# Logic tower: the last turned units are gathered ahead of the remaining fields, and the adds of those begin two slots later

### What is the reference?

```python
# e: [512, 8, 1024], one embedding row per field; not_idx = [2, 3], and_pairs = [[0, 1], [2, 3]], or_pairs = [[4, 5]]
t  = tanh(relu(e[:, not_idx] @ Wn1 + bn1) @ Wn2 + bn2)
iv = e with the fields of not_idx replaced by t
and_out = relu(concat(iv[a], iv[b]) @ Wa1 + ba1) @ Wa2 + ba2      # for each AND pair
or_out  = relu(concat(iv[a], iv[b]) @ Wo1 + bo1) @ Wo2 + bo2      # for each OR pair
remaining = 1 - processed                                          # fields that are in no pair
z = (and_out.sum(1) + or_out.sum(1) + einsum('bfh,f->bh', iv, remaining)) / count
y = relu(relu(concat(z, dense_ctx) @ W_top1 + b_top1) @ W_top2 + b_top2) @ W_top3
```

### What was edited?

Of the 24 units the last six are turned one to three slots earlier (slots 51, 53, 54, 56, 57 and 59 in place of 52, 54, 56, 58, 60 and 62). On GpSimd all their gathers now stand ahead of the wait for slot 55, and the gathers of the remaining fields follow in one run. The adds of the remaining fields begin in slot 60 in place of 58, and so end in slot 75 in place of 73.

```diff
@@ -128,11 +128,11 @@
     HOME = {2: 2, 3: 3, 4: 4, 5: 5, 6: 3, 7: 5}
     UNITS = [(s, bt) for s in SLOT_ORDER for bt in range(BT)]
     TURNED = {s: BT * (n + 1) for n, s in enumerate(SLOT_ORDER)}
-    turn_at = dict(zip((5, 8, 11, 14, 17, 20, 23, 26, 28, 30, 31, 33, 35, 38, 41, 44, 48, 50, 52, 54, 56, 58, 60, 62),
+    turn_at = dict(zip((5, 8, 11, 14, 17, 20, 23, 26, 28, 30, 31, 33, 35, 38, 41, 44, 48, 50, 51, 53, 54, 56, 57, 59),
                        range(len(UNITS))))
 
 
-    REM_FIRST = 58
+    REM_FIRST = 60
     N_REM = NF * BT
 
     with ExitStack() as ctx:
@@ -448,18 +448,13 @@
                     add_to_plain(product_of(t + 2)[0], product_of(t + 2)[2])
                 if t + 2 in turn_at:
                     gather_quarters(turn_at[t + 2])
-            pool.wait_ge(used, pair(AND, 6, 3) + 1)
-            for bt in range(BT):
-                rem_gather(0, bt)
-            for t in range(W_OR, W_OR + 7):
+            for t in range(W_OR, W_OR + KT):
                 if t + 2 in turn_at:
                     gather_quarters(turn_at[t + 2])
-                if t >= REM_FIRST:
-                    for r in range((t - REM_FIRST) * 2, (t - REM_FIRST) * 2 + 2):
-                        if r + BT < N_REM:
-                            rem_gather((r + BT) // BT, r % BT)
-            for r in range((W_OR + 7 - REM_FIRST) * 2, N_REM - BT):
-                rem_gather((r + BT) // BT, r % BT)
+            pool.wait_ge(used, pair(AND, 6, 3) + 1)
+            for f in range(NF):
+                for bt in range(BT):
+                    rem_gather(f, bt)
             pool.wait_ge(turned, len(UNITS))
             pool.memset(dense_raw, 1.0).then_inc(tail_filled, 1)
             pool.memset(dense_w_raw, 0.0).then_inc(tail_filled, 1)
```

### What did one profiled run look like?

The page is one execution under the profiler, slowest core; times in us unless marked ns, Lnnn a source line. Parts: engine busy times, 40 slices in busy tenths (PEclk is TensorE's granted clock), DMA queues, the critical chain, the costliest instruction groups (busy, mean ns, idle before and its releaser), DMA issues.

```text
span 544.3 us, 6047 instructions
## 1 busy us (share of the span) xinstructions
PE 528.2 (97%) x2354; PEld 435.7 (80%) x2354; DVE 389.0 (71%) x364; ACT 233.6 (43%) x252; POOL 238.9 (44%) x191
## 2 busy tenths in 40 slices
PE   6799999999999999999999999898999999999997
PEld 6588888888888888888888888776888888888885
DVE  5476888785878797846867983698786985754742
ACT  2344756654557543535355444222322633222422
POOL 5228708148425885581644505787757220000000
PEclk9799999999999999999999999999999999999999
DMA  7967958468395886675644435488888796132200
GB/s 230 369 106 134 214 187 210 121 120 178 129 291 171 192 177 137 138 146 89 185 134 156 140 118 193 169 288 315 308 322 337 269 215 188 77 117 77 79 0 0
DMA packets 37983, 95.62 MB, mean 176 GB/s; under 512 B 4470, under 2 KB 5110, under 8 KB 37954
## 3 DMA queue, kind: packets, MB, share of 16 engines
q0 software_dynamic: 20416, 54.74, 39.3%
q1 hardware_dynamic: 17250, 40.40, 21.6%
q10 hardware_dynamic: 288, 0.09, 0.1%
HBM read 93.12 MB, written 2.10 MB: 175 GB/s over the span
## 4 chain that ended last, share of the span: by engine, by line
PE 88%; DVE 4%; DMA 3%; POOL 3%; issue 2%; ACT 0%; SPq 0%; DVEq 0%
PE mm L485 29%; PE mm L486 29%; PE mm L487 29%; POOL nat L401 2%; DMA fld<-table,field_rows_i 1%; DMA w_ring<-Wn 1%; POOL fld L401 1%; DVE w_lo L813 1%; DMA nat<-table,quarter_rows 1%; PE mm L496 1%; DVE fld L974 0%; DVE fld L872 0%; DVE acc L967 0%; PE mm L630 0%; DVE x_lo L824 0%
## 5 line engine op out<-in xcount | busy, mean ns | idle before, releaser
L485 PE MATMUL mm<-x_hi,w_hi 128*128 128x512 f32 x744 | 291.3, 392 | 7.9 <-DVE w_lo L813 4.6
L486 PE MATMUL mm<-x_lo,w_hi 128*128 128x512 f32 x744 | 290.5, 390 | 0.0
L487 PE MATMUL mm<-x_hi,w_lo 128*128 128x512 f32 x744 | 290.5, 390 | 0.0
L485 PEld LDWEIGHTS mm<-x_hi,w_hi 128*128 128x128 f32 x744 | 140.3, 189 | 39.0 <-DVE w_lo L813 5.8
L487 PEld LDWEIGHTS mm<-x_hi,w_lo 128*128 128x128 f32 x744 | 140.2, 188 | 29.4
L486 PEld LDWEIGHTS mm<-x_lo,w_hi 128*128 128x128 f32 x744 | 140.3, 189 | 28.9
L401 POOL DMA_INDIRECT nat<-table,quarter_rows x96 | 129.0, 1344 | 61.2 <-DVE fld L872 34.5
L650 ACT ACTIVATE w_hi<-w_ring 128x1024 fp32r<-128x1024 f32 x69 | 73.2, 1063 | 190.2 <-PE mm L487 187.0
L813 DVE TENSOR_TENSOR w_lo<-w_ring,w_hi 128x1024 fp32r<-128x1024 f32 x69 | 84.0, 1218 | 60.9 <-ACT w_hi L650 60.8
L401 POOL DMA_INDIRECT fld<-table,field_rows_i x32 | 49.8, 1557 | 39.9 <-PE mm L487 19.5
L872 DVE STREAM_TRANSPOSE fld<-nat 128x1024 f32<-128x1024 f32 x24 | 51.7, 2155 | 9.1 <-DMA nat<-table,quarter_rows 9.1
(11 more groups left out here) (111 smaller groups left out, 280.7 us busy)
## 6 DMA issues: line engine op xcount, KB each, us to landing
w_ring<-Wa SPq DMA_DIRECT2D x24, 512.0 KB, 3.8
w_ring<-Wo SPq DMA_DIRECT2D x24, 512.0 KB, 3.8
w_ring<-Wn SPq DMA_DIRECT2D x16, 512.0 KB, 4.5
w_sum<-Wn POOLq DMA_DIRECT2D x12, 512.0 KB, 5.8
w_sum<-Wa POOLq DMA_DIRECT2D x12, 512.0 KB, 5.9
w_ring<-Wt SPq DMA_DIRECT2D x5, 512.0 KB, 3.3
w_sum<-Wn SPq DMA_DIRECT2D x4, 512.0 KB, 7.6
w_ring<-Wn POOLq DMA_DIRECT2D x4, 512.0 KB, 8.6
```

The costliest lines, as they stand in the source:

```text
L485: pe.matmul(bank, wh, xh, start=first, stop=False, skip_group_check=True)
L486: pe.matmul(bank, wh, xl, start=False, stop=False, skip_group_check=True)
L487: return pe.matmul(bank, wl, xh, start=False, stop=last, skip_group_check=True)
```

### What were the times without the change?

| | |
|---|---|
| time, median of 3 runs | 547.51 us (544.17 to 548.06) |
| the profiled execution: time, span | 546.1 us, 544.3 us |
| PE busy | 528.2 us (97%) |
| DVE busy | 389.0 us (71%) |
| POOL busy | 238.9 us (44%) |
| ACT busy | 233.6 us (43%) |
| granted TensorE clock, mean | 0.994 |

### What happened to the run time?

The kernel now needs 0.85% less time.

| | before | changed |
|---|---|---|
| median | 547.86 us (544.07 to 550.18) | 543.02 us (540.54 to 546.71) |
| profiled execution: time, span | 546.1 us, 544.3 us | 542.23 us, 540.4 us |
| PE busy | 528.2 us (97%) | 527.5 us (98%) |
| DVE busy | 389.0 us (71%) | 388.4 us (72%) |
| POOL busy | 238.9 us (44%) | 244.0 us (45%) |

The ratio is 0.9915, with a 95% interval of 0.9893 to 0.9936: the kernel is 4.84 us faster by the medians, and 3.9 us by the spans of the two traces. Both are within 1%, as was forecast.

The account below looks back on a forecast made before the run. TensorE, busy 97% of the span, was taken as the bound, with VectorE up to two slots ahead. From a typical run near 547 us, -4.6 + 1.9 = -2.7 us gave 544.3 us, range 541.0 to 547.5.

Parts of the forecast that it names:

- What was removed: OR stage: gathers queued behind the wait for slot 55 idle VectorE 7.59 us; TensorE's 4.6 us of `w_lo` waits should go.
- the catching up: OR stage: VectorE recovering from its late unit, with adds in the same slots, costs TensorE 4.6 us in three `w_lo` waits.
- What was given back: Mix stage: VectorE stands some 11 us for the reloaded sum; the ninth slot's tile is ready about 1.9 us late.
- The sum of the prediction: Whole kernel: -4.6 us in the OR stage plus 1.9 us in the mix stage, -2.7 us.
- The way to slower: Mix stage: reload takes 5 us longer among weight loads, stall exceeds the gain, time near 549 us; over 1% slower 0.05.

### Why was the prediction right?

**The main cause.** The kernel became 4.84 us faster (ratio 0.9915, 0.9893 to 0.9936) because three stalls of TensorE in the OR stage (slots 56 to 71; a slot is one weight tile with its 24 matmuls) went. They came from quarter gathers that stood in GpSimd's queue behind row gathers that had to wait for slot 55: with the four quarter gathers of one unit moved ahead of that wait and nothing else, the OR stage shrank from 89.48 to 83.46 us, as in the changed kernel. About 2 us of the gain was lost in the mix stage (slots 72 to 87), nearly all of it in one new stall. Both were forecast: 544.3 us, in a range of 541.0 to 547.5; it came to 543.02.

**What was removed.** The prediction said that the gathers of the last three units stood behind row gathers that wait for slot 55, that VectorE idled 7.59 us at the turn (its transpose of a gathered unit), and that this, with the adds in the same slots, cost TensorE its three waits for `w_lo` (the low part of a weight tile, split off by VectorE). The runs bear this out, and the idle time and the adds were both needed for the first stall. From the end of the splits of slot 58 (336.8 us) to the end of TensorE's work on that slot (347.15 us, the last matmul's start at 346.92 and 0.23) VectorE had 10.4 us. It needed 7.6 for the wait, 2.1 for the turn, 1.3 for two adds and 1.1 for the split: 12.1 us, 1.7 too many, and the first wait is 1.72 us. Without the wait it needs 4.5 us. With four gathers moved ahead and nothing else, the kernel took 540.1 us (ratio 0.9864) and no wait of TensorE was left in either stage. With the adds begun two slots later and nothing else, the 7.34 us of idle time stayed, and with the turn and the split it came to 10.5 us, for which there were again 10.4: the OR stage had no listed wait either, and was only 0.4 us longer (83.86 us) than with the gathers moved.

The prediction put the other two stalls (1.05 and 1.81 us) down to the catching up and the adds. The trace of the kernel before shows one thing more: ahead of each of them VectorE stood again, for rows, at the second add of a slot.

```profile
359.25 1.32 DVE L978 SCALAR_TENSOR_TENSOR fld<-fld,rem_e 128x1024 f32<-128x1024 f32 x1 [1.07 <-DMA fld<-table,field_rows_i]
...
372.31 1.28 DVE L978 SCALAR_TENSOR_TENSOR fld<-fld,rem_e 128x1024 f32<-128x1024 f32 x1 [2.51 <-DMA fld<-table,field_rows_i]
```

The split for which TensorE waited is the next instruction behind each of these adds. The kernel with four gathers moved had such waits for rows too (4.4 us in six, the longest 1.9 us) and no stall, so they don't make one by themselves; how much of the two stalls is theirs was not tested.

**What was mis-sized.** The prediction put the gain at 4.6 us, the sum of the waits; the OR stage became 6.0 us shorter (89.48 us before and 83.46 us after, from the split of slot 58 to the first matmul of the mix stage). A wait counts only the time between the modelled end of a matmul (0.39 us long) and the start of the next, while the pipelined ones start 0.227 us apart. The first stall in TensorE's timeline of the kernel before:

```profile
346.92 0.39 PE L487 MATMUL mm<-x_hi,w_lo 128*128 128x512 f32 x1
349.03 0.50 PE L485 MATMUL mm<-x_hi,w_hi 128*128 128x512 f32 x1 [1.72 <-DVE w_lo L813]
349.36 0.40 PE L486 MATMUL mm<-x_lo,w_hi 128*128 128x512 f32 x1
```

From start to start it is 2.11 us, 1.88 more than usual, and the next start comes 0.33 us later, 0.10 more: a wait of 1.72 us costs 1.98 us. Over the three waits that makes some 0.8 us. A fourth wait of 0.2 us, for `x_lo` (the low part of a field tile), was left out of the sum and cost 0.5 us by the starts. Together that is 5.9 of the 6.0 us.

**What was given back.** The prediction said that the adds would end near 436 us, the sum be back near 460, VectorE stand some 11 us for it, and the ninth mix slot be ready near 464.7 us, 1.9 us late. The changed kernel shows 435.5, 459.0, 10.80 and 463.45 us (the end of the `x_lo` split; TensorE starts at 463.59), with a wait of 1.70 us that costs 1.9 us by the starts. The mix stage lost 2.2 us in all; the other 0.3 us, which the prediction didn't have, lies behind VectorE's run of adds and NOT weightings at 439.88 us. With the turn of the reloaded sum two slots later and the rest of the change as it is, the wait was gone and the kernel took 539.49 us (0.9856); with the whole change but the adds begun at slot 58 again it was gone too, at 540.68 us, and the OR stage was as short (83.45 us). So the delay of the adds bought nothing that the order of the gathers didn't already give, and is the whole of the new stall.

**The rest.** The sum of the prediction was -2.7 us; the spans differ by 3.9 us and the medians by 4.84. The forecast time came as near as 1.3 us in part by luck: it started from 547 us, 0.9 below the median of the kernel before. About 0.9 us of the difference of the medians is not in the two traces: the profiled execution of the kernel before lies 1.8 us below its median, that of the changed kernel 0.8 us. A candidate stands in the last section; no trace of the kernel before shows it, so this share stays open.

**The way to slower** that the prediction named was a reload that takes 5 us longer among the weight loads. It didn't: from the end of the last add to the landing it took 23.6 us, 24.2 before.

### What carries over to other kernels?

In a queue that works in order, every transfer behind a wait inherits that wait (19.51 us on GpSimd here): put the transfers whose buffers are free ahead of it. Four gathers moved alone gave 540.1 us here, and all twelve, with the adds left at slot 58, 540.68 us, which isn't told apart from it. What cost the whole change (543.02 us) its last 2 us was the delay that came with it, so try each part of a change by itself. VectorE, with a lead of two slots, idled here for 7.3 us at a cost of 0.4 us, and 7.6 us with two adds behind it stalled TensorE by 2.0 us, so add up all that stands between two of its deadlines before blaming one item. When work is moved later, follow it to its last consumer: here VectorE already stood 1.07 us for a round trip of 24 us through DRAM, which its lead covered, and two slots of delay made that 10.80 us, which it did not.

### What was not expected of the hardware?

In one trace a stall of TensorE was followed by a drop of its clock, which cost another 1.6 us. In the profiled execution of the kernel whose adds begin two slots later and that has nothing else of the change, TensorE had waited 2.08 us until 464.60 us, ran four matmuls, and slowed down (timeline of TensorE in that kernel):

```profile
464.60 0.47 PE L485 MATMUL mm<-x_hi,w_hi 128*128 128x512 f32 x1 [2.08 <-DVE x_lo L1002]
...
465.59 0.48 PE L486 MATMUL mm<-x_lo,w_hi 128*128 128x512 f32 x1
465.87 0.63 PE L487 MATMUL mm<-x_hi,w_lo 128*128 128x512 f32 x1
466.29 0.63 PE L485 MATMUL mm<-x_hi,w_hi 128*128 128x512 f32 x1
...
468.43 0.63 PE L487 MATMUL mm<-x_hi,w_lo 128*128 128x512 f32 x1
468.85 0.54 PE L485 MATMUL mm<-x_hi,w_hi 128*128 128x512 f32 x1
469.24 0.40 PE L486 MATMUL mm<-x_lo,w_hi 128*128 128x512 f32 x1
```

The same stretch by the view of busy time (stretch, length, busy time and instructions of PE, PEld, DVE, ACT and POOL, granted clock, DMA share, GB/s):

```profile
465.50:470.00 4.50, 4.50 (x15) 3.53 (x14) 4.50 (x5) 0.00 (x0) 0.00 (x0) 0.62 0.49 168
470.00:472.00 2.00, 2.00 (x11) 1.63 (x10) 2.00 (x2) 0.03 (x1) 0.00 (x0) 1.00 0.55 166
```

From 465.87 to 468.85 us the starts are 0.43 us apart, which is the lower of the clock's two levels (1.2 of 2.4 GHz); then they are 0.23 again. With 0.20 us lost on each of seven, and the steps into and out of it, that is about 1.6 us. The Trainium skill, "TensorE: Matmul & The Clock Gate", section "Wait — 56ns, not 53.3ns?", gives 426.7 ns between the starts of matmuls of 512 columns at the lower level, and the trace agrees (0.43 us); the 215.7 ns that it gives for the upper level is 227 ns here. The stall of 1.70 us in the profiled execution of the changed kernel was not followed by such a drop, nor were the three of the kernel before: from 33 us on the granted clock is 1.00 in both traces, and it is 0.90 in the first 33 us. The mean granted clock of single executions suggests that others of them had one. Of the kernel before, 14 of the 23 executions that were taken with the experiments had 0.991 or less; its profiled one has 0.994, which the first 33 us alone account for. Of the changed kernel it was 6 of 20, of the one with the adds' delay and nothing else 6 of 10, of the one with four gathers moved ahead and nothing else, whose trace has no stall between 33 and 530 us, none of 4, and of the one with the later turn of the sum, likewise without a stall, none of 6. But of the changed kernel with the adds put back to slot 58, whose trace has no such stall either, it was 2 of 12, so a low mean clock isn't tied to these stalls alone. Executions of one mean clock lie nearer to the 3.9 us of the traces: 0.997 gives medians of 544.80 us (5 executions) and 541.21 us (3), 3.6 us apart, 0.994 gives 4.2 us (4 and 11) and 0.991 gives 4.6 us (9 and 4). All this fits the 0.9 us which the two traces leave open, but wasn't tested.
